# Order of the attention, transposes and routed logits at the start of the dense stage of an AdaLN block

### What is the reference?

```python
h = _layernorm(x) * (1 + ca) + sa
x = x + ga * attn(h)                 # q = elu(h Wq)+1, k = elu(h Wk)+1, out = q (k^T v) / (q . sum k), then Wo
h = _layernorm(x) * (1 + cb) + sb
# ffn: logits = h / |h| @ router_w; the two largest of softmax, renormalised, are the weights
combine = sum(one_hot(selected, 8) * rw[..., None])
out = sum over e of combine[:, e, None] * (h @ Wa[e] @ Wb[e])
x = x + gb * out
```

### What does the change do?

On TensorE `attention(TG + 1)` is issued before `transpose_h(dense(TG))`, and in `experts_up` the routed logits (`before`) stand behind the first quarter (k == 0) of the up product, and the dense logits behind the second (`at` is 1 again). On ScalarE `copy_h2T` comes before `square_sum(TG)`. On VectorE `end_rows(TG - 1)` moves behind `scale_up(TG)`, and `ratio`, which it reads, gets a second buffer with a wait in `top2`.

```diff
-    ratio = small("ratio", [P, 1])
+    ratio = [small(f"ratio{n}", [P, 1]) for n in range(2)]
...
-                nc.scalar.activation(ratio[:], gap[:], ACT.Exp).then_inc(ratio_ready, 1)
+                nc.scalar.activation(ratio[n % 2][:], gap[:], ACT.Exp).then_inc(ratio_ready, 1)
...
             square_rows(TG - 1)
             store_rows(TG - 1)
+            copy_h2T(TG - 1)
             square_sum(TG)
-            copy_h2T(TG - 1)
             exp_gap(TG - 1)
...
                 dve.wait_ge(combine_step, base + 3)
+                dve.wait_ge(ratio_ready, n)
                 nc.vector.tensor_tensor(gap[:], top[:, 1:2], top[:, 0:1], ALU.subtract).then_inc(combine_step, 1)
...
             norm_2(TG + 1, (lambda: choose(TG - 1),))
-            end_rows(TG - 1)
             top2(TG)
             scale_up(TG)
+            end_rows(TG - 1)
             rest_of_hT(dense(TG + 1))
...
-                    if k == 1 and before is not None:
+                    if k == 0 and before is not None:
                         before()
...
             next(last_q)
+            attention(TG + 1)
             pe.wait_ge(qzT_lo_ready, TG + 2)
             transpose_h(dense(TG))
-            attention(TG + 1)
             transpose_h2(TG - 1)
             pe.wait_ge(router_ready, 2)
             pe.wait_ge(wa_ready, 2 * TB)
-            experts_up(TG, before=lambda: route(TG - 1), at=2)
+            experts_up(TG, before=lambda: route(TG - 1))
             transpose_h(dense(TG + 1))
```

More of the change, by code:

```diff
@@ L1220, in end_rows @@
                 dve.wait_ge(ratio_ready, n + 1)
-                nc.vector.tensor_scalar(ratio_1[:], ratio[:], 1.0, None, ALU.add).then_inc(weight_step, 1)
+                nc.vector.tensor_scalar(ratio_1[:], ratio[n % 2][:], 1.0, None, ALU.add).then_inc(weight_step, 1)
                 nc.vector.tensor_copy(meta[:, n % ROWS, :, 0:2].bitcast(U32), token_no[:, :, n, :].rearrange("p j k -> p k j"))
@@ L1225, in end_rows @@
                 dve.wait_ge(weight_step, 2 * n + 2)
-                nc.vector.tensor_tensor(meta[:, n % ROWS, 1, 2:3], ratio[:], meta[:, n % ROWS, 0, 2:3],
+                nc.vector.tensor_tensor(meta[:, n % ROWS, 1, 2:3], ratio[n % 2][:], meta[:, n % ROWS, 0, 2:3],
                                         ALU.mult).then_inc(meta_ready, 1)
@@ L1332, in top2 @@
                 dve.wait_ge(ratio_ready, n + 1)
-                nc.vector.tensor_scalar(ratio_1[:], ratio[:], 1.0, None, ALU.add).then_inc(combine_step, 1)
+                nc.vector.tensor_scalar(ratio_1[:], ratio[n % 2][:], 1.0, None, ALU.add).then_inc(combine_step, 1)
                 dve.wait_ge(combine_step, base + 6)
@@ L1336, in top2 @@
                 dve.wait_ge(combine_step, base + 7)
-                nc.vector.tensor_tensor(weight[:, 1:2], ratio[:], weight[:, 0:1], ALU.mult).then_inc(combine_step, 1)
+                nc.vector.tensor_tensor(weight[:, 1:2], ratio[n % 2][:], weight[:, 0:1], ALU.mult).then_inc(combine_step, 1)
                 dve.wait_ge(combine_step, base + 8)
```

### What does the profiler show before the change?

The page is one execution under the profiler, slowest core; times in us unless marked ns, Lnnn a source line. Parts: engine busy times, 40 slices in busy tenths (PEclk is TensorE's granted clock), DMA queues, the critical chain, the costliest instruction groups (busy, mean ns, idle before and its releaser), DMA issues.

```text
span 431.7 us, 6901 instructions
## 1 busy us (share of the span) xinstructions
PE 406.8 (94%) x2131; PEld 326.0 (76%) x2131; DVE 344.0 (80%) x738; ACT 161.6 (37%) x338; POOL 184.8 (43%) x225
## 2 busy tenths in 40 slices
PE   5999999999899999999998989989999999999996
PEld 1578777886778888888775868767887887887876
DVE  6778988889797999999999875987637637637796
ACT  2836556634324332332433321243453443442101
POOL 0054444423544654664661421172474474462211
PEclk9999999999999999999999989999999999999999
DMA  7999800242041032021222935035145245132933
GB/s 272 390 388 395 310 0 0 97 172 121 19 144 49 26 49 27 27 49 25 30 58 55 396 27 196 24 75 148 55 144 149 62 140 170 37 131 79 375 132 147
DMA packets 27089, 55.98 MB, mean 130 GB/s; under 512 B 6637, under 2 KB 7021, under 8 KB 26288
## 3 DMA queue, kind: packets, MB, share of 16 engines
q1 hardware_dynamic: 21712, 43.21, 30.7%
q0 software_dynamic: 4192, 10.26, 8.1%
q10 hardware_dynamic: 1152, 2.10, 1.3%
HBM read 40.70 MB, written 16.70 MB: 133 GB/s over the span
## 4 chain that ended last, share of the span: by engine, by line
PE 39%; DVE 31%; issue 11%; POOL 7%; ACT 6%; DMA 4%; SPq 0%; ACTq 0%; POOLq 0%; DVEq 0%
PE bank L1534 10%; PE bank L1712 3%; PE bank L1780 3%; DMA x_blk<-h_rows,meta_blk 3%; PE bank L1753 3%; PE bank L1754 2%; DVE bn L1024 2%; DVE den L1165 2%; ACT hT_hi L725 2%; DVE q_ksum L1163 2%; PE bank L1789 2%; POOL var_eps L539 2%; PE bank L1795 2%; PE bank L1790 2%; DVE h L1043 2%
## 5 line engine op out<-in xcount | busy, mean ns | idle before, releaser
L1534 PE MATMUL bank<-w_hi,hT_hi 128*128 128x512 f32 x188 | 55.3, 416 | 0.0
L1534 PE MATMUL bank<-w_lo,hT_hi 128*128 128x512 f32 x188 | 50.8, 392 | 0.1
L1534 PE MATMUL bank<-w_hi,hT_lo 128*128 128x512 f32 x188 | 50.6, 391 | 0.0
L539 POOL TENSOR_SCALAR var_eps<-mean_var 128x1 f32<-128x1 f32 x24 | 14.4, 599 | 78.1 <-DVE mean_var L1027 77.7
L1534 PEld LDWEIGHTS bank<-w_lo,hT_hi 128*128 128x128 f32 x188 | 35.2, 188 | 8.4 <-DVE w_lo L1052 0.5
L1534 PEld LDWEIGHTS bank<-w_hi,hT_lo 128*128 128x128 f32 x188 | 35.2, 188 | 8.0 <-DVE hT_lo L1048 0.3
L637 POOL DMA_INDIRECT parts<-y_blk,meta_blk x23 | 23.9, 1041 | 39.6 <-DVE y_blk L1287 36.0
L1534 PEld LDWEIGHTS bank<-w_hi,hT_hi 128*128 128x128 f32 x188 | 32.8, 189 | 6.2 <-issue 1.4
L560 POOL TENSOR_TENSOR k_acc<-k_acc,k_sb 128x512 f32<-128x512 f32 x14 | 24.3, 1738 | 24.0 <-DVE k_sb L1077 24.0
L1043 DVE SCALAR_TENSOR_TENSOR h<-h,rstd,mods 128x512 f32<-128x512 f32 x24 | 24.6, 1023 | 9.7 <-POOL rstd L541 9.3
L629 POOL DMA_INDIRECT x_blk<-h_rows,meta_blk x23 | 23.8, 1033 | 15.0 <-DMA meta_blk<-slots 9.5
(11 more groups left out here) (231 smaller groups left out, 1002.0 us busy)
## 6 DMA issues: line engine op xcount, KB each, us to landing
xq<-x SPq DMA_DIRECT2D x18, 256.0 KB, 4.1
wmod_raw<-wmod SPq DMA_DIRECT2D x4, 1024.0 KB, 15.0
part<-parts SPq DMA_DIRECT2D x16, 256.0 KB, 5.4
out<-xq SPq DMA_DIRECT2D x15, 256.0 KB, 2.6
wmod_raw<-wmod SPq DMA_DIRECT2D x4, 512.0 KB, 5.3
wo_f<-wo SPq DMA_DIRECT2D x2, 1024.0 KB, 10.9
wa_raw<-wa SPq DMA_DIRECT2D x1, 2048.0 KB, 17.2
wb_raw<-wb SPq DMA_DIRECT2D x1, 2048.0 KB, 19.9
```

The source lines that it names most:

```text
L539: nc.gpsimd.tensor_scalar(var_eps[:], mean_var[:, 1:2], LN_EPS, None, ALU.add).then_inc(var_ready, 1)
L1534: last = mm(dst, part[:, cols(k)], w_of(k), start=(part is hi and w_of is w_hi_of and k == 0), stop=(part is passes[2][0] and w_of is pass ...
```

### How fast was the old version?

| | before |
|---|---|
| time, median of three runs | 433.54 us (431.61 to 435.35) |
| the profiled execution's own time | 433.75 us |
| its span in the trace | 431.7 us |
| TensorE (PE) busy | 406.8 us, 94% of the span |
| VectorE (DVE) busy | 344.0 us, 80% |
| ScalarE (ACT) busy | 161.6 us, 37% |
| GpSimd (POOL) busy | 184.8 us, 43% |
| mean granted TensorE clock | 0.996 |

### What was expected?

TensorE was taken as the bounding engine around the change, with VectorE's chain deciding its second wait. A gain of 0.8 us without the clock, about 2.4 with it, led to 431.8 us, range 429.8 to 434.2.

### Did it help?

New time over old: 0.9968, so close to no change.

| | before | after |
|---|---|---|
| time, median of 22 runs | 433.52 us (431.61 to 435.35) | 431.99 us (430.69 to 432.95) |
| the profiled execution's own time | 433.75 us | 430.72 us |
| its span in the trace | 431.7 us | 428.7 us |
| its mean granted TensorE clock | 0.996 | 1.0 |

The kernel became faster by 0.32%: the ratio is 0.9968, with a 95% interval of 0.9957 to 0.9979. The two profiled executions differ by 3.0 us, twice the difference of the medians. They were not granted the same TensorE clock, so the effect of the clock has to be kept apart from that of the order of the work.

What follows compares the result with a forecast made beforehand.

Steps and rivals of the forecast that it cites:

- VectorE's chain: VectorE before the scaled product: 0.45 us from earlier routed logits, about 0.4 from moving `end_rows`; scaled product 0.8 us sooner.
- The attention moved over TensorE's 1.7 us wait for `h`: TensorE before `transpose_h(dense(TG))`: attention covers the wait; about 1.1 of 1.7 us return as a wait at the routed logits.
- The clock: TensorE behind the scaled product's wait: cut to about 1.4 us, clock expected to stay up, saving about 1.65 us, less certain.
- The strongest way to end slower: New wait at routed logits runs longer, lowers the clock; scaled product 1.5 us later, 435 us; slower by over 1%: 0.03.
- its two sums: Whole kernel: a gain of 0.8 us if the clock does not stay up, about 2.4 us if it does.

### Why the total was right and two of its steps were not

The main cause of the gain is VectorE's chain between `choose` of the last routed tile and the scaling of the first dense tile's up product: the routed logits reach it earlier, and `end_rows` no longer stands in it. With this alone, the attention in its old place, the kernel took 430.76 us, as little as with the whole change at full clock (430.88). In the traces TensorE's transposes of the scaled product begin 1.04 us sooner. Filling TensorE's idle stretches with spare matmuls, which held the clock up in every run, left 431.97 us with the old order and 430.91 with the new one: 1.06 us by order alone. The median fell by 1.53 us, from 433.52 to 431.99. Among runs at the same clock it fell by 1.3 (432.18 to 430.88) and 1.4 (433.60 to 432.17). The 0.2 to 0.4 us above the order's 1.06 is not explained.

**The attention moved over TensorE's 1.7 us wait for `h`: the forecast called its effect partly given back, and the step failed further than that.** It reckoned that the wait would lose its cause and that about 1.1 of the 1.7 us would come back as a wait before the routed logits, which leaves TensorE 0.6. The wait did vanish, and 0.98 plus 0.16 us came back as waits. But the rest was lost too, in no wait that the trace lists: TensorE came to the scaled product at 249.32 us, and at 249.33 in the kernel before. With the attention alone put back, TensorE waited 1.70 us again and the kernel was no slower. The wait was slack. What ended last was VectorE, which in the kernel before had stood idle 1.43 us before `choose`; and the moved attention delayed VectorE on that very path, by 0.82 to 0.86 us. The forecast had that delay in its sum, at 0.95.

**VectorE's chain: right in mechanism, undersized.** Forecast were 0.45 us from the earlier routed logits and 0.4 from `end_rows`, 0.8 in all. The traces show 0.56 at `choose`, which is the idle 1.43 us less the measured delay, and 1.05 at `top2`, where `end_rows` is out of the way as well; with `end_rows` alone put back, 0.45 us of it returned. The routed logits carry the larger part. With them and the copy they wait for put back, the kernel took 431.98 us at full clock (3 runs) and 432.77 at the lower one (9 runs), 1.1 and 0.6 us more than with the whole change; with `end_rows` put back it was 0.86 and 0.21 us more. Their new place works only together with the copy: in the trace with both put back the copy ran behind the sum of squares, which waits for GpSimd's norm, and ended at 242.92 us, where the routed logits of the kernel after start at 241.55.

**The clock: this step failed.** The forecast read a granted clock of 0.50 behind the old 1.87 us wait for the scaled product, took a wait shortened to about 1.4 us to be enough to keep the clock up, and put 1.6 us on that. (The 1.4 does not follow from its other terms: 1.87 less the 0.8 gained by VectorE, plus the 0.6 that it left TensorE, is about 1.7.) The clock has two levels here, and the profiled executions sit on different ones: 0.50 and 0.51 from 251.2 to 254.5 us before, 1.00 there after. But over all runs the lower mean clock, 0.996, came in 22 of 45 runs of the kernel before and in 15 of 22 of the kernel after (and, by their times, in 16 of the 22 of the kernel before that were run with these), and where it came it cost 1.1 to 1.4 us and not 1.6. The second wait did shrink, from 1.87 to 0.84 us, and the change opened another, 0.98 us before the routed logits, which brought the drop back: with that wait alone filled with spare matmuls all 6 runs were at full clock, with the attention put back, which also removes it, all 8. In the kernel before, both waits were filled at once (12 of 12 runs at full clock), so which of the two brings the drop there is not separated; in its trace the clock is down right behind the second. The Trainium skill, TensorE: Matmul & The Clock Gate, in its Part 1, names two levels of the array's clock, 2.4 and 1.2 GHz, set by how busy the array has been. By that rule, the trace agrees: its windows show 1.00 and 0.50 and, where a stretch lies across a change, values between.

The strongest way to end slower, as the forecast put it, was that the new wait would run longer than reckoned and lower the clock. It was no longer (0.98 us against 1.1), but in two thirds of the runs the low clock came with it all the same, and cost 1.3 us (430.88 against 432.17); the logits were still earlier, so the sum stayed on the faster side. The forecast of 431.8 us stood between its two sums, 0.8 us gained without the clock and 2.4 with it. That 431.99 was measured is in part luck, from errors that cancel: a clock gain that did not come on average, and an order worth 0.2 us more than forecast in the traces and about 0.5 more between runs at equal clock.

Where in the kernel after the clock falls was not seen: its profiled execution was at full clock. In the trace with the routed logits and their copy put back it fell at about 245.1 us, behind a wait of 1.45 us.

### What carries over to other kernels?

A wait of the busiest engine is worth removing only if that engine also ends last behind it; follow the wait that comes next and ask which engine it hangs on, as here VectorE, idle before one small operation. The Trainium skill, Perfetto Trace Analysis, Optimization Strategies, advises that, when the matmul engine idles for others, the engines that block the critical path be worked on. The runs here agree: the wait for the scaled product lay on it (1.04 us won), the wait for `h`, just as plain in the list of waits, did not. When two profiles are compared, look at the mean granted clock of each and of every run first: the spans here differ by 3.0 us, the kernels by 1.1 to 1.5.

### What was not expected of the hardware?

In this kernel idle stretches of TensorE far shorter than the low-clock stretch behind them (3.3 us, from 251.2 to 254.5 us of the kernel before) do harm, and not by their length alone. With a wait of 1.70 us and one of 0.67 us that ends 12.6 us later (the attention put back) the clock was lowered in none of 8 runs; with one of 0.98 and one of 0.84 us, ending 8.6 us apart (the whole change), in 15 of 22. Four spare matmuls in the 0.98 us wait, 1.09 us of work in the trace, into a bank that nothing reads before it is written again, were enough to prevent it in all 6 runs: 430.75 us against a median of 431.99.
